# A graph network kernel whose TensorE signals are sent by a drain behind the matmuls

## The diff under test

A helper `done_by` puts a drain on TensorE's queue and lets the drain count the semaphore. In `conv_edges`, `rel_edges`, `plain_edges` and the softmax pieces that the first two share, the count is taken off the last matmul and given to such a drain right behind it. The projections, the node stages, `one_hot_tables` and `scatter_edges` keep the count on the matmul. The order of the matmuls, the waits and the other engines' programs are the same.

```diff
+    def done_by(pe, name):
+
+        nc.tensor.drain().then_inc(sem(name), 1)
...
             nc.tensor.transpose(pM[:, 0:128], b["alpha"][:, par, :, :].rearrange("p h t -> p (h t)"),
-                                ident[:, :]).then_inc(sem(tag + "lt"), 1)
-
-        def tails_to_rows(b, tag, pM):
+                                ident[:, :])
+            done_by(pe, tag + "lt")
+
+        def tails_to_rows(pe, b, tag, pM):
             C = b["C"]
             nc.tensor.matmul(pM[0:C, 128:256], b["F"][:, :, P - 1], ident[:, :], start=True, stop=True)
-            nc.tensor.matmul(pM[0:C, 256:384], b["B"][:, :, 0], ident[:, :], start=True,
-                             stop=True).then_inc(sem(tag + "rows_ready"), 1)
+            nc.tensor.matmul(pM[0:C, 256:384], b["B"][:, :, 0], ident[:, :], start=True, stop=True)
+            done_by(pe, tag + "rows_ready")
...
# turn_carries: "ini_ready", turn_weights: "att_turned", in the same way
...
# conv_edges: scores and sums
-                        last.then_inc(sem(tag + "qx"), 1)
+                        done_by(pe, tag + "qx")
...
-                        last.then_inc(sem(tag + "agg"), 1)
+                        done_by(pe, tag + "agg")
...
# rel_edges: scores_turn, scores and sums
-                        last.then_inc(sem(tag + "turned"), 1)
+                        done_by(pe, tag + "turned")
...
-                        last.then_inc(sem(tag + "qx"), 1)
+                        done_by(pe, tag + "qx")
...
-                        last.then_inc(sem(tag + "agg"), 1)
+                        done_by(pe, tag + "agg")
...
# plain_edges
-                            last.then_inc(sem(tag + "agg"), 1)
+                            done_by(pe, tag + "agg")
```

More of the change, by code:

```diff
@@ L462, in turn_alpha @@
             nc.tensor.transpose(pM[:, 0:128], b["alpha"][:, par, :, :].rearrange("p h t -> p (h t)"),
-                                ident[:, :]).then_inc(sem(tag + "lt"), 1)
-        def tails_to_rows(b, tag, pM):
+                                ident[:, :])
+            done_by(pe, tag + "lt")
+        def tails_to_rows(pe, b, tag, pM):
             C = b["C"]
             nc.tensor.matmul(pM[0:C, 128:256], b["F"][:, :, P - 1], ident[:, :], start=True, stop=True)
-            nc.tensor.matmul(pM[0:C, 256:384], b["B"][:, :, 0], ident[:, :], start=True,
-                             stop=True).then_inc(sem(tag + "rows_ready"), 1)
+            nc.tensor.matmul(pM[0:C, 256:384], b["B"][:, :, 0], ident[:, :], start=True, stop=True)
+            done_by(pe, tag + "rows_ready")
         def turn_tails(pe, b, tag, G, pM):
             pe.wait_ge(sem(tag + "tails_ready"), G + 1)
-            tails_to_rows(b, tag, pM)
+            tails_to_rows(pe, b, tag, pM)
         def turn_sum_tails(pe, b, tag, G, pM):
@@ L487, in turn_carries @@
             nc.tensor.matmul(pM[:, 384 + C:384 + 2 * C], b["ini_row"][:, 1, :], ident[0:C, 0:C], start=True,
-                             stop=True).then_inc(sem(tag + "ini_ready"), 1)
+                             stop=True)
+            done_by(pe, tag + "ini_ready")
         def copy_alpha(act, b, tag, G, pM):
@@ L505, in turn_weights @@
             nc.tensor.matmul(pX[:, 128:128 + C], head_sel[:, :], b["factor"][:, :], start=True, stop=True)
-            nc.tensor.transpose(pX[:, 0:128], b["ex"][:, :], ident[:, :]).then_inc(sem(tag + "att_turned"), 1)
+            nc.tensor.transpose(pX[:, 0:128], b["ex"][:, :], ident[:, :])
+            done_by(pe, tag + "att_turned")
         def copy_weights(act, b, tag, par, G, pX):
```

## The computation

```python
# block 0, five times (h: 3125 x 128, 4 heads of 32)
q, k, v = h @ Wq + bq, h @ Wk + bk, h @ Wv + bv
alpha = sum(q[dst] * k[src], -1) / sqrt(32)
attn = segment_softmax(alpha, dst)
h = gelu(_layernorm(segment_sum(v[src] * attn, dst) + h @ Ws + bs)) + res   # the last one: gelu alone
# block 1, the relational one (4 edge types)
x_rel = einsum('ni,rio->rno', x, W)
alpha = leaky_relu(sum(concat(x_rel[type, src], x_rel[type, dst]) * a[type], -1), 0.2)
out = segment_sum(x_rel[type, src] * segment_softmax(alpha, (type, dst)), dst)
# block 2, twice
out = segment_sum((h @ W)[src] * norm, dst) + b
# block 3
out = leaky_relu(segment_sum(edge_weight * (x @ W)[src], dst) + bias, 0.01)
# after each block
x = _layernorm(x + block(x))
```

## The kernel as it stood

| | |
|---|---|
| measured, median of 3 | 6647.35 us (6637.74 to 6649.75) |
| profiled execution | 6638.89 us |
| span of the profile | 6637.1 us |
| PE (TensorE matmul) busy | 3941.6 us, 59% |
| DVE (VectorE) busy | 3570.6 us, 54% |
| ACT (ScalarE) busy | 1679.9 us, 25% |
| POOL (GpSimd) busy | 3897.6 us, 59% |
| DMA, mean of the span | 113 GB/s |

### One profiled run, no edit

One profiled execution on the slowest core, in us unless ns is written; L12 is line 12 of the kernel. 1 busy time (PEld: TensorE's weight loads), 2 busy tenths in 40 slices (PEclk: granted clock), 3 DMA queues, 4 the chain that ended last, 5 costly groups with the idle time before them and its releaser, 6 DMA issues. The chain is left out here.

```text
span 6637.1 us, 93741 instructions
## 1 busy us (share of the span) xinstructions
PE 3941.6 (59%) x19564; PEld 3208.4 (48%) x19565; DVE 3570.6 (54%) x10479; ACT 1679.9 (25%) x3838; POOL 3897.6 (59%) x3855
## 2 busy tenths in 40 slices
PE   3566656665666666666665777764443444655554
PEld 2455455545664556455644655643333333444443
DVE  5566556655665566556645777763334333644441
ACT  3233323332333233223333433310000000111110
POOL 0777277727772777277715444405775777388882
PEclk9677767776777677767775777665555555755557
DMA  7655265526552655366523111101111111466664
GB/s 238 184 171 176 86 183 172 174 83 186 172 176 85 184 173 177 90 186 177 174 81 70 40 37 37 39 3 48 51 51 46 52 51 51 91 106 105 106 91 109
DMA packets 790158, 748.41 MB, mean 113 GB/s; under 512 B 173570, under 2 KB 668307, under 8 KB 789395
## 3 DMA queue, kind: packets, MB, share of 16 engines
q0 software_dynamic: 199680, 383.63, 23.9%
q1 hardware_dynamic: 544594, 338.32, 17.5%
q10 hardware_dynamic: 45504, 22.55, 1.2%
HBM read 645.28 MB, written 98.76 MB: 112 GB/s over the span
## 5 line engine op out<-in xcount | busy, mean ns | idle before, releaser
L607 POOL DMA_INDIRECT kvconv<-kv_tab,idx_nowconv x1664 | 1624.7, 976 | 542.7 <-issue 475.2
L607 POOL DMA_INDIRECT rowsg_<-h_tab,idx_nowg_ x832 | 787.1, 946 | 271.4 <-issue 244.3
L1822 POOL DMA_INDIRECT sum_tab<-ysw_,idxw_ x416 | 648.0, 1558 | 140.6 <-issue 119.0
L607 POOL DMA_INDIRECT rows_r<-rel_tab,idx_now_r x416 | 408.4, 982 | 392.6 <-DVE msg_r L1330 282.2
L607 POOL DMA_INDIRECT kvlast<-kv_tab,idx_nowlast x416 | 404.0, 971 | 135.4 <-issue 117.9
L1633 PE MATMUL pA0g_<-Sg_,rowsg_ 128*128 128x128 f32 x832 | 215.1, 440 | 341.4 <-DMA rowsg_<-h_tab,idx_nowg_ 287.3
L1633 PE MATMUL pA1g_<-Sg_,rowsg_ 128*128 128x128 f32 x832 | 215.1, 440 | 309.8 <-DMA rowsg_<-h_tab,idx_nowg_ 275.1
L768 PE MATMUL pQ0conv<-qwinconv,STconv 128*128 128x128 f32 x1664 | 304.8, 340 | 146.4 <-DVE prodbconv L888 92.9
L888 DVE TENSOR_TENSOR prodbconv<-kvconv,pQ0conv 128x512 f32<-128x512 f32 x208 | 143.1, 688 | 426.7 <-DMA kvconv<-kv_tab,idx_nowconv 401.7
L768 PE MATMUL pQ1conv<-qwinconv,STconv 128*128 128x128 f32 x1664 | 347.8, 377 | 37.3 <-DVE prodbconv L888 30.6
L1633 PEld LDWEIGHTS pA0g_<-Sg_,rowsg_ 128*128 128x128 f32 x832 | 185.2, 327 | 371.1 <-issue 343.0
(11 more groups left out here) (639 smaller groups left out, 9720.5 us busy)
## 6 DMA issues: line engine op xcount, KB each, us to landing
qwinconv<-q_tab SPq DMA_DIRECT2D x1664, 64.0 KB
st8conv<-st_tab SPq DMA_DIRECT2D x52, 512.0 KB
kvconv<-kv_tab,idx_nowconv POOLq DMA_INDIRECT x1664
s8conv<-s_tab SPq DMA_DIRECT2D x52, 512.0 KB
qwinlast<-q_tab SPq DMA_DIRECT2D x416, 64.0 KB
hwinw_<-h_tab SPq DMA_DIRECT2D x416, 64.0 KB
srcbw_<-in_src_row SPq DMA_DIRECT2D x104, 256.0 KB
sum_tab<-zero ACTq DMA_DIRECT2D x56, 256.0 KB, 3.7
```

The source lines that it names most:

```text
L607: nc.gpsimd.indirect_dma_start(rows[:, par * TG + t, :], None, tab, bass.IndirectOffsetOnAxis(ap=idx_now[:, par, t:t + 1], axis=0)).then_i ...
L1822: nc.gpsimd.indirect_dma_start(sum_tab[q % 2 * 4 + j], bass.IndirectOffsetOnAxis(ap=idx[:, t:t + 1], axis=0), ys[:, t, :], None, compute_o ...
```

## A guess before measuring

GpSimd's gathers were taken to bound the convolutions and graph convolutions, the TensorE, ScalarE and VectorE loop the relational edges. Light quads' 31 to 47 us, plus a few us for heavy quads and stage ends, part hidden, gave +38: 6685 us (6655 to 6740).

## Measured

The edit cost 3.1% of the run time.

The kernel with the drains takes 6854.44 us (median of 8, 6847.14 to 6863.76) against 6650.41 us for the kernel before on the same chip (median of 8), a ratio of 1.0308 with a 95% interval of 1.0297 to 1.0319. That is 204 us more, where 38 us more had been forecast.

A forecast was written before the change was run, and what follows sets the result against it.

The forecast's parts named there:

- what holds each stage: Convolution and graph convolution edges: GpSimd's gathers set the pace; relational edges: the TensorE, ScalarE and VectorE loop, GpSimd waiting 282.2 us.
- Wrong step 1: Relational light quads: each drain loses 0.2 to 0.3 us of weight-load overlap, three borders 0.6 to 0.9 us a quad.
- Wrong step 2: Relational light quads: only the drains' borders were priced; the prediction had no term for TensorE's clock.
- the number of quads that pay: Relational stage: four light quads in each of 13 groups, 52 in all, lose 31 to 47 us; heavy quads absorb most.
- Wrong step 3: Ends of the five convolution stages, where no gather hides the signals: a few us more.
- The rival named in the prediction: Whole kernel: a drain costs next to nothing, the loop hides the rest, about 6650 us; within 0.2% had chance 0.19.

## Looking back

### Why the prediction was wrong

**The main cause of the measured outcome.** The kernel loses 204 us mainly because a drain holds TensorE's own queue until the matmuls before it are done, and because in the relational edge stage TensorE's clock falls on top of that. 148.7 us are lost in this stage: with drains in that stage alone the kernel took 6793.1 us against 6644.4 us. With the count put back on the matmul and a drain that counts nothing left behind it, the kernel still took 6779.3 us, so the later signal is worth about 14 us of them, if anything. Drains in the convolutions alone gave 55.3 us; whether the queue or the signal costs there was not tried.

**Right: the direction, and what holds each stage.** The prediction said that the relational stage is held by the loop of TensorE, ScalarE and VectorE, while gathers pace the convolutions and the graph convolutions, and that the kernel gets slower. The relational stage went from 910.2 to 1052.9 us. The graph convolutions lost only 2.4 us of 1199.5 us, and with drains in the convolutions alone these lost about 6 us in five stages as long as gathers were still to be issued.

**Wrong step 1: the price of a border.** The border between two batches of matmuls was put at 0.2 to 0.3 us for each drain, mostly the lost overlap of the next weight load (0.26 us in the trace before). In one quad of the relational stage, followed through both traces, it is 0.37, 0.46 and 0.38 us from start to start, 1.21 us where 0.6 to 0.9 us had been summed. The overlap is gone and a gap stands in its place: the matmuls ahead of the second border end at 4055.23 us (4054.20 + 1.03), and the weight load of the transposes starts at 4055.52 us, 0.29 us later, where it had started 0.26 us earlier. The Trainium skill, "TensorE: Matmul & The Clock Gate", section "Step-by-step: what each phase is for", says that TensorE can pull a weight load ahead of matmuls in flight. By that rule, what a fence takes away is that pull-ahead, and the trace agrees: 0.26 us of overlap before, a gap of 0.29 us after.

**Wrong step 2: the clock was left out.** A light quad is one of the five of each group of eight in which TensorE's batches follow each other closely. One of them grew by 2.74 us, from 4.23 to 6.97 us, and only 1.21 us of it lie at the borders. The other 1.53 us are two batches without a drain, slowed by a granted clock that had stood at 1.00 (2.4 GHz) and then fell to 0.50 (1.2 GHz) in stretches; over the stage the mean fell from 0.71 to 0.64. This was tested by replacing the drains with repeated matmuls that lengthen a light quad by 1.44 us, more than the borders' 1.21 us, but leave no gap. That stage kept a clock of 0.76 and took 1034.1 us, against 1056.2 us with the drains alone. With fewer repeats, 0.89 us for a light quad, it took 991.1 us.

How much of the loss is the clock's is known only roughly. Between these two runs, 1.21 us would cost about 106 us in the stage by a straight line, which is an estimate: 80.9 + (123.9 - 80.9) x 0.32 / 0.55. The drains cost 146.0 us, so 40 us, a quarter, would go to the clock. But the repeats also lengthen the three heavy quads of a group (44.9 us against 41.1 us), which the drains don't (39.9 us). Counted in the light quads, the two batches without a drain make 5.7 of the 13.1 us that a group's light quads lost, over four tenths. By these two counts the clock has a quarter to somewhat under half, and the held queue has the rest. Both counts are rough, since the repeats don't lie at the same places as the drains and raised the clock above the 0.71 of the kernel before, and since the batches at the borders can be slowed too. Nor does every drain lower the clock: in the convolutions it was 0.70 to 0.74 before and 0.74 to 0.75 after. Why it fell in the one stage and not in the other stays open. The Trainium skill, same page, section "What's actually happening", has TensorE's clock at either 1.2 or 2.4 GHz, by how busy the engine was lately. Both levels stand in the 3 us stretches of this trace, as 0.50 and 1.00.

**A small miss: the number of quads that pay.** The prediction took four quads of each of 13 groups to be light and let them pay, 52 in all. Over twelve groups it is five of eight quads that got longer, from 24.8 to 37.9 us together, 2.6 us each, and the three heavy ones became 1.1 us shorter together. The group of eight quads went from 61.9 to 72.0 us (mean distance between GpSimd's copies of the next group's indices), 121 us for the twelve distances between 13 groups, and another 22 us lie behind the last such copy, in the end of the stage (167.6 us before, 189.3 us after). So the count was nearly right, and the price of a quad was three to four times too low.

**Wrong step 3: the ends of the convolutions.** "A few us" for the ends of five stages were 48.5 us with drains in the convolutions alone, from the last gather's start to the end of each stage: 4.5 to 13.1 us for each. In the third convolution TensorE had 186 weight loads left behind the last gather where it had 142, and nothing hides them there. The gathers themselves hid what the prediction let them hide, but for about 6 us.

The rival named in the prediction, that the loop hides a nearly free drain and the time stays at 6650 us, is refuted by 204 us.

### What to carry to other kernels

Put the count on the last matmul itself and keep drains out of a stage where TensorE is dense: in a quad of the relational stage a drain cost 0.37 to 0.46 us at each border, and its later signal was not the expensive part there. When gaps are added to a dense TensorE stage, price the change at both clock levels: look at the granted clock in short stretches and count what each batch would take at the lower one (here a light quad without drains took 4.23 us at the one and 7.96 us at the other). Where gathers pace a stage, count its end apart: TensorE can fall behind while they go on, and nothing hides the rest of its work once the last one is issued.

### What the runs showed of the hardware

- More work did not bring the clock back where the drains stayed. With eight repeated matmuls and no drains the relational stage's clock rose from 0.71 to 0.76 (TensorE busy for 836.7 of 1034.1 us); with the drains it was 0.63, and with the drains and five repeated matmuls 0.66 (busy for 924.4 of 1156.7 us).
- The same drains did not lower the clock in the convolutions: 0.70 to 0.74 in the five edge stages before, 0.74 to 0.75 after.
- A repeated matmul in float32 on operands already in place lengthened a light quad by 0.18 us (0.89 us for five, 1.44 us for eight), less than the 0.26 us that I had reckoned from the batches.
- In the graph convolutions, with a drain behind each of 208 quads, that part of the kernel grew by 2.4 us of 1199.5 us: where the gathers pace a stage and TensorE is often idle, a drain is nearly free.
